# A column norm in a cross-attention kernel: one over the square root taken on a 128x8 tile, with four DMAs a batch, in place of Sqrt, Ln and Exp over 128x1024

## The chip, the cores and the metric

The kernel runs on 1 core of one Trainium2 chip. Times are microseconds (us) of device time. The program is one launch over all 32 batches; the median of three runs of the kernel before is the time to compare with.

## The reference

For each of 32 batches x is 128 channels by 1024 positions, and so is the context ctx. Cut to what matters:

```python
def attend(q, k, v):                                # x normalised over its last axis; ctx; ctx
    qh = softmax(Wq q, over the 64 of a head) / 8   # 8 heads of 64
    kh = softmax(Wk k, over the 1024 positions)
    out = Wo (context(kh, Wv v) applied to qh) + bo # 128 x 1024
    norm = max(sqrt(sum over the 128 channels of out * out), 1e-12)
    return out / norm * g * sqrt(128)
x = x + attend(layernorm(x), ctx, ctx)
x = x + layernorm(x) @ W.T + bias                   # W is 1024 x 1024, dequantised from 4 bits
```

The change concerns `norm`: 1024 numbers for a batch, one for each position. All values are fp32; most products are made of three passes of fp32r matmuls on a rounded part and a remainder (`_hi`, `_lo`).

## The kernel before

It is written engine by engine, in program order, with counting semaphores; nothing is scheduled by a compiler. Each engine runs `iteration(t)` for t from -1 to 33, and each iteration has eight slots, i = 0 to 7. Iterations 3 to 29 are a loop with registers, the others are written out. Iteration t works on several batches at once: it does the queries and the attention of batch t, the keys of batch t+1 (`keys`), the norm, the residual and the second layer norm of batch t-1 (`tail`), and the feed-forward product of batch t-2 (`feed`). So one iteration is one batch of throughput. In iteration 31 the keys are over, in iteration 32 the queries as well.

An engine executes its instructions in order, and an instruction whose semaphore isn't there yet holds everything behind it. In slot i, for the queries of part i of a batch (128 of the 1024 positions), the steps are

- PE (TensorE): `turn_q(i-2)` transposes part i-2, then `q_logit(i+1)`. In slots 3 to 6 `k_logit(0)` to `k_logit(3)` into the tile `kl`, in 4 to 7 `turn_k`. The feed-forward product (`ffn`) fills the room between. `squares(0)` and `squares(1)`, in slots 1 and 3, sum the squared output over the channels with a matrix of ones, so the sums come out alike on all 128 partitions, in one of two PSUM banks `tb` that all transposes share in turn.
- DVE (VectorE): `k_maximum(i-4)`, which needs the whole `kl`; then, for the queries, `q_total(i-1)`, `q_maximum(i)`, `q_reciprocal(i-1)`, `q_subtract(i)`, and `lo_q(i-2)`, the remainder after a transposition. In slot 4 also `normalise_x(0, 1)`, line 736, for the next batch.
- POOL (GpSimd): `scale_q(i-1)` multiplies the exponentials by one over their sum. `turn_q(i-1)` on PE, in the slot after, needs it.
- ACT (ScalarE): all exponentials and most copies out of PSUM.
- SP issues the large DMAs, in order: xa, xr, cx, and the store of the output.

The norm of batch t-1 before: DVE copies the two halves of the sums into `nrm` and takes the maximum with 1e-24 (line 743, slots 1 and 3). ACT takes the Sqrt in slot 3, with a table load ahead and one behind it (lines 604 and 605), and in slot 4 Ln (line 614) and Exp with scale -1 (line 649), which gives a first value `r0` of one over the norm. A Newton step sharpens it: POOL multiplies (line 901, slot 5), DVE does the rest in slot 5 (line 842). In slot 6 DVE multiplies the output `o1` by it (line 847), and POOL adds the residual (line 930).

Of the kernel before, what the change touches and what calls it, by code (L numbers as in the profile page):

```python
# [24 lines left out]
F32 = mybir.dt.float32  # L25
# [59 lines left out]
def build(nc, x, ctx_in, wq, wk, wv, wo, bo, g, w_q4, w_scale, f_bias, out):  # L85
# [6 lines left out]
    with ExitStack() as stack:  # L92
        def sb(name, shape, dt=F32):
            return stack.enter_context(nc.sbuf_tensor(name, shape, dt))
# [4 lines left out]
        def sem(name):  # L99
# [12 lines left out]
        g_neg, bg_neg = sb("g_neg", [P, 1]), sb("bg_neg", [P, 1])  # L112
        pow_half, eps_c = sb("pow_half", [P, 1]), sb("eps_c", [P, 1])
# [14 lines left out]
        r0 = scratch  # L128
# [48 lines left out]
        norm_done, ln_done, r0_done, xT_hi_done = sem("norm_done"), sem("ln_done"), sem("r0_done"), sem("xT_hi_done")  # L177
# [3 lines left out]
        xn_done, r_done, o_scaled = sem("xn_done"), sem("r_done"), sem("o_scaled")  # L181
# [4 lines left out]
        ve1_done, rs1_done, ve2_done, rs2_done, newton, x1_done, x1b_done = (  # L186
            sem("ve1_done"), sem("rs1_done"), sem("ve2_done"), sem("rs2_done"), sem("newton"), sem("x1_done"), sem("x1b_done"))
# [56 lines left out]
        def _(sp):  # L244
# [15 lines left out]
            def iteration(t):  # L260

                def value(v):
                    return v if isinstance(v, int) else sp.snap(v)

                row = {d: value((t + d) * P) for d in (1, -1, 2, -2) if live(t, d)}
                x_free, x1_used, c_turned, done = (value(v) for v in (2 * t + 2, t - 1, 2 * t + 4, 2 * t - 2))
                if live(t, 1) and not (isinstance(t, int) and t == -1):

                    until(sp, xn_lo_done, x_free)
                    sp.dma_start(xa[:], x_d[bass.ds(row[1], P), :]).then_inc(x_loaded, 16)  # L270
                if live(t, -1):

                    if isinstance(t, int) and t == 1:
                        until(sp, w_bits, 2 * UNITS)
                    until(sp, x1b_done, x1_used)
                    until(sp, xn1_done, x1_used)
                    sp.dma_start(xr[:], x_d[bass.ds(row[-1], P), :]).then_inc(res_loaded, 16)
                if live(t, 2):

                    until(sp, turned["cT"], c_turned)  # L280
                    sp.dma_start(cx[:], c_d[bass.ds(row[2], P), :]).then_inc(ctx_loaded, 16)
                if live(t, -2):

                    until(sp, result, done)
                    sp.dma_start(out_d[bass.ds(row[-2], P), :], x1b[:]).then_inc(stored, 16)
# [227 lines left out]
        def _(act):  # L513
# [9 lines left out]
            def iteration(t):  # L523
# [35 lines left out]
                def leave_out(half, delay):  # L559
                    wait(act, turned["ss"], 2, t, delay, half)  # L560
                    nc.scalar.activation(sq_hi[:], ob[:], ACT.Square, bias=bo_c[:]).then_inc(sq_hi_done, 1)
                    if half == 0:
                        wait(act, x1_done, 1, t, delay - 1, 1)
                    nc.scalar.activation(o1[:, half * HALF:(half + 1) * HALF], ob[:], ACT.Identity,  # L564
                                         bias=bg_neg[:], scale=g_neg[:]).then_inc(o1_done, 1)
# [13 lines left out]
                for i in range(SLOTS):  # L579
# [30 lines left out]
                    if i == 4 and tail:  # L610
                        wait(act, norm_done, 1, t, -1, 1)
                        wait(act, a_ready, 1, t, 0, 1)
                        wait(act, a_lo_done, 1, t, 0, 1)
                        nc.scalar.activation(r0[:], nrm[:], ACT.Ln).then_inc(ln_done, 1)
# [42 lines left out]
        def _(dve):  # L657
# [43 lines left out]
            def iteration(t):  # L701
# [37 lines left out]
                def copy_squares(half):  # L739
                    wait(dve, turned["ss"], 2, t, -1, half + 1)  # L740
                    if half == 0:
                        wait(dve, turned["xT"], 2, t, -2, 2)
                    nc.vector.tensor_scalar(nrm[:, half * HALF:(half + 1) * HALF], bank_of(t, "ss", half)[:],
                                            NORM_MIN * NORM_MIN, None, ALU.max).then_inc(taken["ss"], 1)

# [7 lines left out]
                for i in range(SLOTS):  # L753
# [13 lines left out]
                    if i in (1, 3) and tail:  # L767
                        copy_squares(i // 2)
# [67 lines left out]
                    if i == 5 and tail and not keys:  # L836
                        wait(dve, r0_done, 1, t, -1, 1)
                        nc.vector.tensor_tensor(nrm[:], nrm[:], r0[:], ALU.mult).then_inc(newton, 1)
                    if i == 5 and tail:

                        wait(dve, newton, 1, t, -1, 1)
# [17 lines left out]
        def _(pool):  # L859
# [13 lines left out]
            def iteration(t):  # L873
# [83 lines left out]
```

## Time and profile before

| | us |
|---|---|
| median of 3 runs | 1581.8 (1580.81 to 1583.97) |
| span of the profiled execution, first to last instruction | 1579.6 |
| TensorE busy in the span | 1515.5 |
| VectorE busy | 1300.3 |
| ScalarE busy | 1043.7 |
| GpSimd busy | 827.2 |

The profile describes one execution, and gives its span and not its time from outside. The median of the runs lies 2.2 us above that span, and this is counted as what lies around it. Busy times are of instructions; matmuls are pipelined and overlap by their records, so TensorE can be busy all the time at the pace of 0.23 us for one 128x512 matmul.

### The profile page before, as it was taken

The page shows a single profiled execution, that of the slowest core. Times are in us where ns is not written, and L with a number is a line of the kernel's source. Part 1 is how long each engine was busy: PE and PEld are TensorE (multiplying, and loading weights), DVE is VectorE, ACT ScalarE, POOL GpSimd, SP SyncE. Part 2 cuts the span into 40 slices and gives each one's busy share as a digit, 9 for nine tenths or more (in the row PEclk, how much of TensorE's full clock was granted, in tenths as well). Part 3 has the DMA queues.
Part 4 walks back from the last instruction along what each step waited for, and adds up shares of the span by engine and source line. Part 5 has one row for each costly group of instructions (what it writes and reads, how often), then busy time and mean ns, then how long its engine had stood idle before and what let it go on. Part 6 is the DMA issues. An engine that isn't in the chain of part 4 may idle for free.

```text
span 1579.6 us, 24199 instructions
## 1 busy us (share of the span) xinstructions
PE 1515.5 (96%) x7388; PEld 1156.8 (73%) x7388; DVE 1300.3 (82%) x2157; ACT 1043.7 (66%) x1686; POOL 827.2 (52%) x689
## 2 busy tenths in 40 slices
PE   5688999999999999999999999999999999999987
PEld 4455777777777777778777777777777787777765
DVE  6878888888888888888888898888889888888963
ACT  4357776666777666677766667766667776666742
POOL 3445555555455555545555554555555555555540
PEclk9999999999999999999999999999999999999988
DMA  3110111111101111110111111111111111111000
GB/s 115 34 40 27 39 43 51 42 53 53 40 27 53 41 52 53 42 48 30 53 40 53 53 40 41 39 53 40 53 53 40 40 40 53 40 53 53 14 33 35
DMA packets 23958, 71.13 MB, mean 45 GB/s; under 512 B 3712, under 2 KB 7296, under 8 KB 23936
## 3 DMA queue, kind: packets, MB, share of 16 engines
q1 hardware_dynamic: 22208, 69.28, 12.6%
q10 hardware_dynamic: 1728, 1.57, 0.3%
q8 instruction: 12, 0.20, 0.1%
q14 instruction: 10, 0.08, 0.0%
HBM read 54.07 MB, written 16.78 MB: 45 GB/s over the span
## 4 chain that ended last, share of the span: by engine, by line
PE 89%; DVE 5%; ACT 2%; issue 2%; POOL 1%; DMA 0%; SPq 0%; DVEq 0%
PE ob L396 13%; PE yb L236 7%; PE yb L238 7%; PE yb L237 7%; PE tb L349 7%; PE tb L340 7%; PE ob L236 4%; PE kl L236 4%; PE kl L238 4%; PE ob L238 4%; PE kl L237 4%; PE ob L237 4%; PE ql L236 3%; PE ql L238 3%; PE ql L237 3%; PE tb L357 3%
## 5 line engine op out<-in xcount | busy, mean ns | idle before, releaser
L879 POOL TENSOR_TENSOR qs<-qs,q_rz 128x512 f32<-128x512 f32 x256 | 267.6, 1045 | 398.2 <-DVE q_rz L721 397.3
L535 ACT ACTIVATE qs<-qs 128x512 f32<-128x512 f32 x256 | 162.6, 635 | 228.2 <-DVE qs L711 227.4
L530 ACT CAST qT_hi<-tb 128x512 fp32r<-128x512 f32 x256 | 150.5, 588 | 157.6 <-PE tb L340 157.6
L396 PE MATMUL ob<-kT,cT 128*128 128x512 f32 x512 | 240.3, 593 | 0.9 <-ACT o L564 0.9
L236 PE MATMUL yb<-wT_hi,xT_hi 128*128 128x512 f32 x504 | 221.3, 439 | 1.3 <-DVE x1b L751 0.8
L238 PE MATMUL yb<-wT_hi,xT_lo 128*128 128x512 f32 x504 | 201.3, 399 | 0.0
L237 PE MATMUL yb<-wT_lo,xT_hi 128*128 128x512 f32 x504 | 199.7, 396 | 0.0
L711 DVE TENSOR_TENSOR qs<-ql,q_max 128x512 f32<-128x512 f32 x256 | 176.4, 689 | 0.0
L717 DVE TENSOR_REDUCE q_rz<-qs 128x8 f32<-128x512 f32 x256 | 172.6, 674 | 3.7 <-ACT qs L535 2.6
L726 DVE TENSOR_TENSOR qT_lo<-tb,qT_hi 128x512 fp32r<-128x512 f32 x256 | 171.6, 670 | 4.6 <-ACT qT_hi L530 4.6
L706 DVE TENSOR_REDUCE q_max<-ql 128x8 f32<-128x512 f32 x256 | 174.0, 680 | 0.0
L731 DVE TENSOR_REDUCE k_nmax<-kl 128x1 f32<-128x1024 f32 x128 | 155.5, 1215 | 22.1 <-PE kl L238 22.1
L542 ACT ACTIVATE ek<-kl,k_nmax 128x1024 f32<-128x1024 f32 x128 | 143.9, 1124 | 26.5 <-DVE k_nmax L731 26.5
L340 PE MATMUL tb<-ident,qs 128*128 128x128 f32 x1024 | 154.3, 273 | 6.2 <-POOL qs L879 5.2
L340 PEld LDWEIGHTS tb<-ident,qs 128*128 128x128 f32 x1024 | 126.6, 141 | 43.8 <-POOL qs L879 8.8
L550 ACT COPY kT<-tb 128x512 f32<-128x512 f32 x256 | 136.6, 587 | 20.0 <-PE tb L349 20.0
L349 PE MATMUL tb<-ident,ek 128*128 128x128 f32 x1024 | 136.1, 276 | 11.8 <-ACT ek L542 11.2
L349 PEld LDWEIGHTS tb<-ident,ek 128*128 128x128 f32 x1024 | 112.7, 141 | 41.6 <-ACT ek L542 34.7
L396 PEld LDWEIGHTS ob<-kT,cT 128*128 128x128 f32 x512 | 92.0, 190 | 69.6 <-issue 64.4
L885 POOL TENSOR_TENSOR xn_lo<-xa,xn_hi 128x512 fp32r<-128x512 f32 x64 | 81.8, 1278 | 91.8 <-ACT xn_hi L571 91.8
L236 PE MATMUL ql<-wqT_hi,xn_hi 128*128 128x512 f32 x256 | 122.9, 480 | 0.0
L761 DVE TENSOR_TENSOR scratch<-kl,k_rz 64x512 f32<-64x512 f32 x64 | 44.1, 689 | 95.5 <-PE kl L404 94.5
(113 smaller groups left out, 3517.8 us busy)
## 6 DMA issues: line engine op xcount, KB each, us to landing
cx<-in_ctx_dram SPq DMA_DIRECT2D x32, 512.0 KB, 3.2
xa<-in_x_dram SPq DMA_DIRECT2D x32, 512.0 KB, 3.3
xr<-in_x_dram SPq DMA_DIRECT2D x32, 512.0 KB, 3.2
out_dram<-x1b SPq DMA_DIRECT2D x32, 512.0 KB, 2.6
xr<-in_L_ffn_weight_q_dram ACTq DMA_DIRECT2D x12, 128.0 KB, 2.1
bias_bc<-in_L_ffn_bias_dram SPq DMA_DIRECT2D x1, 512.0 KB, 6.0
xr<-in_L_ffn_weight_q_dram SPq DMA_DIRECT2D x4, 128.0 KB, 6.5
kT<-in_L_xattn_Wk_dram SPq DMA_DIRECT2D x1, 256.0 KB, 2.9
```

The costliest lines, as they stand in the source:

```text
L236: pe.matmul(dst, w_hi, m_hi, start=start, stop=False)
L237: pe.matmul(dst, w_hi, m_lo, start=False, stop=False)
L238: return pe.matmul(dst, w_lo, m_hi, start=False, stop=stop)
L340: mm = pe.transpose(bank[:, j * P:(j + 1) * P], qs[:, i % 4, j * P:(j + 1) * P], ident[:])
L349: mm = pe.transpose(bank[:, c * P:(c + 1) * P], ek[:, n * P:(n + 1) * P], ident[:])
L396: mm = pe.matmul(ob[:], cT[:, c, :], kT[:, c, :], start=(c == 0), stop=(c == NC - 1))
L535: nc.scalar.activation(qs[:, i % 4, :], qs[:, i % 4, :], ACT.Exp).then_inc(q_exp, 1)
L706: nc.vector.tensor_reduce(q_max[:, i % 2, :], heads(ql[i % 2][:]), AX_X, ALU.max).then_inc(q_max_done, 1)
L711: nc.vector.tensor_tensor(heads(qs[:, i % 4, :]), heads(ql[i % 2][:]), q_max[:, i % 2, :].unsqueeze(2).to_broadcast([P, HEADS, DH]), ALU.s ...
L717: nc.vector.tensor_reduce(q_rz[:, i % 4, :], heads(qs[:, i % 4, :]), AX_X, ALU.add).then_inc(q_sum_done, 1)
L726: nc.vector.tensor_tensor(qT_lo[at], bank_of(t, "qT", i)[:].rearrange("p (j n) -> p j n", j=JC), qT_hi[at], ALU.subtract).then_inc(taken[" ...
L879: nc.gpsimd.tensor_tensor(v, v, q_rz[:, i % 4, :].unsqueeze(2).to_broadcast([P, HEADS, DH]), ALU.mult).then_inc(q_scaled, 1)
```

## The change

The sums of squares are needed on one partition only, as all have the same. ACT copies partition 0 of them, in two halves of 1x512, into the first row of `nrm`. SP then writes that row to DRAM, reads it back as a tile `ss8` of 128x8, and, when DVE has taken the maximum and POOL has raised it to the power -0.5 (the operation that the kernel uses already on 128x1 for the layer norms), writes `ss8` to DRAM and reads it back as one row for all 128 partitions into `nrm`. Sqrt, Ln, Exp, both table loads and the Newton step are gone. The sign of the scale of `o1` changes, as the Newton step had given the negative.

```diff
+                if live(t, -1):                                        # SP, between the loads of xr and cx
+                    until(sp, taken["ss"], 2 * t)
+                    sp.dma_start(ss_d.rearrange("(o n) -> o n", o=1), nrm[0:1, :]).then_inc(ss_out, 16)
+                    until(sp, ss_out, 16 * t)
+                    sp.dma_start(ss8[:], ss_d.rearrange("(p k) -> p k", p=P)).then_inc(ss_in, 16)
+                    until(sp, rn_done, t)
+                    sp.dma_start(rn_d.rearrange("(p k) -> p k", p=P), ss8[:]).then_inc(rn_out, 16)
+                    until(sp, rn_out, 16 * t)
+                    sp.dma_start(nrm[:], rn_d.rearrange("(o n) -> o n", o=1).to_broadcast([P, N])).then_inc(rn_loaded, 16)
...
+                def copy_squares(half):                                # ACT
+                    wait(act, turned["ss"], 2, t, -1, half + 1)
+                    if half == 0:
+                        wait(act, turned["xT"], 2, t, -2, 2)
+                    nc.scalar.copy(nrm[0:1, half * HALF:(half + 1) * HALF], bank_of(t, "ss", half)[0:1, :]
+                                   ).then_inc(taken["ss"], 1)
...
-                    if i == 3 and tail:
-                        wait(act, taken["ss"], 2, t, -1, 2)
-                        nc.scalar.activation(nrm[:], nrm[:], ACT.Sqrt).then_inc(norm_done, 1)
-                        nc.scalar.preload_act_table_set("natural_log_exp_and_others")
+                    if i in (1, 3) and tail:
+                        copy_squares(i // 2)
...
-                        nc.scalar.activation(r0[:], nrm[:], ACT.Ln).then_inc(ln_done, 1)
...
-                        nc.scalar.activation(r0[:], r0[:], ACT.Exp, scale=-1.0).then_inc(r0_done, 1)
...
-                    if i in (1, 3) and tail:                           # DVE
-                        copy_squares(i // 2)
...
-                        nc.vector.scalar_tensor_tensor(out=nrm[:], in0=nrm[:], scalar=-2.0, in1=r0[:],
-                                                       op0=ALU.add, op1=ALU.mult).then_inc(r_done, 1)
+                    if i == 4 and tail:
+                        wait(dve, ss_in, 16, t, -1, 16)
+                        nc.vector.tensor_scalar(ss8[:], ss8[:], NORM_MIN * NORM_MIN, None, ALU.max).then_inc(ss_max, 1)
                     if i == 6 and tail:
-                        wait(dve, r_done, 1, t, -1, 1)
+                        wait(dve, rn_loaded, 16, t, -1, 16)
...
                 for i in range(SLOTS):                                 # POOL
-                    if i == 5 and tail and keys:
-                        wait(pool, r0_done, 1, t, -1, 1)
-                        nc.gpsimd.tensor_tensor(nrm[:], nrm[:], r0[:], ALU.mult).then_inc(newton, 1)
+                    if i == 4 and tail:
+                        wait(pool, ss_max, 1, t, -1, 1)
+                        nc.gpsimd.tensor_tensor(ss8[:], ss8[:], pow_half[:], ALU.pow).then_inc(rn_done, 1)
                     if i == 0 and q_old:
                         scale_q(7, -1)
                     if i > 0 and q:
                         scale_q(i - 1, 0)
```

How this moves the instructions of POOL, in the loop from slot 3 to slot 5. `qs<-qs,q_rz` is `scale_q`: the rows below hold those of part 3 and part 4. Before:

```order
L924 TENSOR_TENSOR a_lo<-scratch,a_hi 128x512 [waits a_hi_done]
L197 REGISTER_ALU
L879 TENSOR_TENSOR qs<-qs,q_rz 128x512 [waits q_rz_done]
L901 TENSOR_TENSOR nrm<-nrm,scratch 128x1024 [waits r0_done]
L197 REGISTER_ALU
L879 TENSOR_TENSOR qs<-qs,q_rz 128x512 [waits q_rz_done]
```

And in the changed kernel, where line 896 is the power on 128x8:

```order
L919 TENSOR_TENSOR a_lo<-scratch,a_hi 128x512 [waits a_hi_done]
L896 TENSOR_TENSOR ss8<-ss8,pow_half 128x8 [waits ss_max]
L200 REGISTER_ALU
L874 TENSOR_TENSOR qs<-qs,q_rz 128x512 [waits q_rz_done]
L200 REGISTER_ALU
L874 TENSOR_TENSOR qs<-qs,q_rz 128x512 [waits q_rz_done]
```

The multiplication of the Newton step stood behind the `scale_q` of part 3; the power stands ahead of it.

On DVE, in the loop from slot 4 into slot 6, before; `xa<-xa,mv1,rs1` is `normalise_x`, the last of slot 4, and line 842 the last of slot 5:

```order
L711 TENSOR_TENSOR qs<-ql0,q_max 128x512 [waits qT_turned,q_max_done]
L197 REGISTER_ALU
L736 TENSOR_SCALAR xa<-xa,mv1,rs1 128x512 [waits rs1_done]
L197 REGISTER_ALU
L731 TENSOR_REDUCE k_nmax<-kl 128x1 [waits k_logits]
L717 TENSOR_REDUCE q_rz<-qs 128x8 [waits q_exp]
L726 TENSOR_TENSOR qT_lo<-tb1,qT_hi 128x4x128 [waits qT_hi_done]
L197 REGISTER_ALU
L706 TENSOR_REDUCE q_max<-ql1 128x8 [waits q_logits]
L721 RECIPROCAL q_rz<-q_rz 128x8 [waits q_sum_done]
L711 TENSOR_TENSOR qs<-ql1,q_max 128x512 [waits qT_turned,q_max_done]
L842 SCALAR_TENSOR_TENSOR nrm<-nrm,scratch 128x1024 [waits newton]
```

The same place of the changed kernel, where line 838 is the maximum on 128x8, the last of slot 4:

```order
L720 TENSOR_TENSOR qs<-ql0,q_max 128x512 [waits qT_turned,q_max_done]
L200 REGISTER_ALU
L745 TENSOR_SCALAR xa<-xa,mv1,rs1 128x512 [waits rs1_done]
L838 TENSOR_SCALAR ss8<-ss8 128x8 [waits ss_in]
L200 REGISTER_ALU
L740 TENSOR_REDUCE k_nmax<-kl 128x1 [waits k_logits]
L726 TENSOR_REDUCE q_rz<-qs 128x8 [waits q_exp]
L735 TENSOR_TENSOR qT_lo<-tb1,qT_hi 128x4x128 [waits qT_hi_done]
L200 REGISTER_ALU
L715 TENSOR_REDUCE q_max<-ql1 128x8 [waits q_logits]
L730 RECIPROCAL q_rz<-q_rz 128x8 [waits q_sum_done]
L720 TENSOR_TENSOR qs<-ql1,q_max 128x512 [waits qT_turned,q_max_done]
```

A small instruction that waits for the second DMA has come in at the end of slot 4, behind `normalise_x`; the large ones of lines 743 and 842 are gone from slots 1, 3 and 5.

SP's queue in the loop of the changed kernel, from the load of xr to that of cx:

```order
L280 DMA xr<-in_x_dram 128x1024
L284 DMA ss_rows<-nrm 1x1024 [waits ss_taken]
L200 REGISTER_ALU
L286 DMA ss8<-ss_rows 128x8 [waits ss_out]
L288 DMA rn_rows<-ss8 128x8 [waits rn_done]
L290 DMA nrm<-rn_rows 128x1024 [waits rn_out]
L200 REGISTER_ALU
L294 ISA [waits cT_turned]
L294 DMA cx<-in_ctx_4096_dram 128x1024
```

The four DMAs stand between the two loads, and each waits for what the one before it, or POOL, has made.

## Rows read from the trace of the kernel before

**Rows 1.** The page's head, and its part 1: busy time of TensorE.

```profile
span 1579.6 us, 24199 instructions
...
PE 1515.5 (96%) x7388; PEld 1156.8 (73%) x7388; DVE 1300.3 (82%) x2157; ACT 1043.7 (66%) x1686; POOL 827.2 (52%) x689
```

**Rows 2.** Two whole iterations: us, busy PE PEld DVE ACT POOL, clock, DMA share, GB/s.

```profile
701.17:747.46 46.29, 46.29 (x230) 35.55 (x229) 39.38 (x66) 32.20 (x53) 25.56 (x21) 1.00 0.13 45
747.46:793.70 46.24, 46.24 (x229) 35.55 (x228) 39.32 (x66) 32.14 (x53) 25.56 (x21) 1.00 0.13 45
```

**Rows 3.** Waits of PE: total us, times, longest.

```profile
PE tb L349 <- ACT ek L542: 11.2, 8, 2.8
...
PE tb L340 <- POOL qs L879: 5.2, 6, 2.6
```

**Rows 4.** Timeline of PE in one iteration: start us, us, what.

```profile
723.31 0.40 PE L238 MATMUL kl<-c_hi,wkT_lo 128*128 128x512 f32 x1
...
729.76 0.60 PE L340 MATMUL tb<-ident,qs 128*128 128x128 f32 x4
...
746.56 0.60 PE L340 MATMUL tb<-ident,qs 128*128 128x128 f32 x4
```

**Rows 5.** Timeline of DVE in the same iteration.

```profile
720.81 0.69 DVE L743 TENSOR_SCALAR nrm<-tb 128x512 f32<-128x512 f32 x1
...
724.06 1.21 DVE L731 TENSOR_REDUCE k_nmax<-kl 128x1 f32<-128x1024 f32 x1
...
727.63 0.19 DVE L721 RECIPROCAL q_rz<-q_rz 128x8 f32<-128x8 f32 x1
...
728.36 0.87 DVE L736 TENSOR_SCALAR xa<-xa,mv,rs 128x512 f32<-128x512 f32 x1
...
739.15 1.67 DVE L847 TENSOR_TENSOR o<-o,nrm 128x1024 f32<-128x1024 f32 x1
```

**Rows 6.** Timeline of DVE in iteration 1, line 736, POOL idle beside it.

```profile
102.59 0.54 DVE L736 TENSOR_SCALAR xa<-xa,mv,rs 128x512 f32<-128x512 f32 x1
```

**Rows 7.** Timeline of POOL in the iteration of rows 4.

```profile
727.90 1.04 POOL L879 TENSOR_TENSOR qs<-qs,q_rz 128x512 f32<-128x512 f32 x1 [2.60 <-DVE q_rz L721]
...
743.33 1.04 POOL L879 TENSOR_TENSOR qs<-qs,q_rz 128x512 f32<-128x512 f32 x1
```

**Rows 8.** Timeline of ACT in the iteration of rows 4.

```profile
720.81 0.62 ACT L599 CAST a_hi<-scratch 128x512 fp32r<-128x512 f32 x1
```

**Rows 9.** Groups by line and form: busy us, mean ns, idle before.

```profile
L591 ACT COPY scratch<-ob 128x512 f32<-128x512 f32 x32 | 18.2, 570 | 0.0
...
L896 POOL TENSOR_TENSOR rs<-ve,pow_half 128x1 f32<-128x1 f32 x64 | 35.1, 549 | 5.0
...
L894 POOL TENSOR_TENSOR ve<-mv,eps_c 128x1 f32<-128x1 f32 x64 | 12.2, 191 | 71.8 <-DVE mv L802 71.8
```

**Rows 10.** DMA issues: count, KB each, median us to landing.

```profile
xr<-in_x_dram SPq DMA_DIRECT2D x32, 512.0 KB, 3.2
...
out_dram<-x1b SPq DMA_DIRECT2D x32, 512.0 KB, 2.6
...
xr<-in_L_ffn_weight_q_dram ACTq DMA_DIRECT2D x12, 128.0 KB, 2.1
...
bias_bc<-in_L_ffn_bias_dram SPq DMA_DIRECT2D x1, 512.0 KB, 6.0
...
bo_c<-in_L_xattn_bo_dram SPq DMA_DIRECT2D x1, 0.5 KB, 4.9
```

**Rows 11.** Timeline of ACT and of DVE in iteration 31.

```profile
1510.27 0.63 ACT L535 ACTIVATE qs<-qs 128x512 f32<-128x512 f32 x1 [2.14 <-DVE qs L711]
...
1524.11 1.22 DVE L847 TENSOR_TENSOR o<-o,nrm 128x1024 f32<-128x1024 f32 x1
```

**Rows 12.** Timeline of DVE in iteration 32.

```profile
1545.43 0.69 DVE L743 TENSOR_SCALAR nrm<-tb 128x512 f32<-128x512 f32 x1 [0.82 <-PE tb L425]
...
1553.23 1.23 DVE L847 TENSOR_TENSOR o<-o,nrm 128x1024 f32<-128x1024 f32 x1
```

More of the change, by code:

```diff
@@ L111, in build @@
         bo_c, g_c = sb("bo_c", [P, 1]), sb("g_c", [P, 1])
-        g_neg, bg_neg = sb("g_neg", [P, 1]), sb("bg_neg", [P, 1])
-        pow_half, eps_c = sb("pow_half", [P, 1]), sb("eps_c", [P, 1])
+        g_c8, bg_c8 = sb("g_c8", [P, 1]), sb("bg_c8", [P, 1])
+        ss8 = sb("ss8", [P, N // P])
+        ss_d = nc.dram_tensor("ss_rows", (N,), F32, kind="Internal").ap()
+        rn_d = nc.dram_tensor("rn_rows", (N,), F32, kind="Internal").ap()
+        pow_half, eps_c = sb("pow_half", [P, N // P]), sb("eps_c", [P, 1])
         xa = sb("xa", [P, N])
@@ L127, in build @@
         a_n = scratch[:, HID:2 * HID].rearrange("p (j o) -> p j o", j=JC)
-        r0 = scratch
         a_hi, a_lo = sb("a_hi", [P, JC, P], F32R), sb("a_lo", [P, JC, P], F32R)
@@ L185, in build @@
         q_scaled, xn_lo_done, c_lo_done, a_lo_done, sq_lo_done = sem("q_scaled"), sem("xn_lo_done"), sem("c_lo_done"), sem("a_lo_done"), sem("sq_lo_done")
-        ve1_done, rs1_done, ve2_done, rs2_done, newton, x1_done, x1b_done = (
-            sem("ve1_done"), sem("rs1_done"), sem("ve2_done"), sem("rs2_done"), sem("newton"), sem("x1_done"), sem("x1b_done"))
+        ve1_done, rs1_done, ve2_done, rs2_done, x1_done, x1b_done = (
+            sem("ve1_done"), sem("rs1_done"), sem("ve2_done"), sem("rs2_done"), sem("x1_done"), sem("x1b_done"))
         def wait(eng, semaphore, per, t, delay, n):
@@ L564, in leave_out @@
                     nc.scalar.activation(o1[:, half * HALF:(half + 1) * HALF], ob[:], ACT.Identity,
-                                         bias=bg_neg[:], scale=g_neg[:]).then_inc(o1_done, 1)
+                                         bias=bg_c8[:], scale=g_c8[:]).then_inc(o1_done, 1)
+                def copy_squares(half):
[4 more added lines that the diff above has]
+                                   ).then_inc(taken["ss"], 1)
                 def split_xn(half, delay):
@@ L589, in iteration @@
                         wait(act, m_ready, 1, t, 0, 1)
-                        wait(act, r_done, 1, t, -2, 1)
                         nc.scalar.copy(m_s[:], ob[:]).then_inc(m_copied, 1)
@@ L609, in iteration @@
                         copy_c(i - 5)
[L610 to L613, printed above, removed]
-                        nc.scalar.activation(r0[:], nrm[:], ACT.Ln).then_inc(ln_done, 1)
                     if i in (5, 6) and keys:
@@ L646, in iteration @@
                         leave_out(0, 0)
-                    if i == 4 and tail:
-                        wait(act, ln_done, 1, t, -1, 1)
-                        nc.scalar.activation(r0[:], r0[:], ACT.Exp, scale=-1.0).then_inc(r0_done, 1)
                     if i == 5 and keys:
@@ L667, in _ @@
             dve.wait_ge(small_loaded, 64)
-            nc.vector.tensor_scalar(g_neg[:], g_c[:], -math.sqrt(C), None, ALU.mult).then_inc(s_gneg, 1)
+            nc.vector.tensor_scalar(g_c8[:], g_c[:], math.sqrt(C), None, ALU.mult).then_inc(s_gneg, 1)
             nc.vector.tensor_scalar(w_s2, w_s, 2.0 / 15.0, None, ALU.mult).then_inc(smalls_set, 1)
             dve.wait_ge(s_gneg, 1)
-            nc.vector.tensor_tensor(bg_neg[:], bo_c[:], g_neg[:], ALU.mult).then_inc(smalls_set, 1)
+            nc.vector.tensor_tensor(bg_c8[:], bo_c[:], g_c8[:], ALU.mult).then_inc(smalls_set, 1)
             dve.wait_ge(smalls_set, 3)
@@ L737, in normalise_x @@
                                             ).then_inc(xn_done, 1)
[L739 to L744, printed above, removed]
                 def finish(half, delay):
@@ L835, in iteration @@
                         normalise_x(0, 1)
[L836 to L841, printed above, removed]
-                        nc.vector.scalar_tensor_tensor(out=nrm[:], in0=nrm[:], scalar=-2.0, in1=r0[:],
-                                                       op0=ALU.add, op1=ALU.mult).then_inc(r_done, 1)
+                    if i == 4 and tail:
+                        wait(dve, ss_in, 16, t, -1, 16)
+                        nc.vector.tensor_scalar(ss8[:], ss8[:], NORM_MIN * NORM_MIN, None, ALU.max).then_inc(ss_max, 1)
                     if i == 6 and tail:
-                        wait(dve, r_done, 1, t, -1, 1)
+                        wait(dve, rn_loaded, 16, t, -1, 16)
                         wait(dve, o1_done, 2, t, -1, 2)
```

7 lines of the change are left out of this document (4 added, 3 removed).

## Prediction

> **What bounds the kernel now.** I read the page first: TensorE is busy for 1515.5 us of a span of 1579.6 [rows 1]. A busy share alone proves little with pipelined matmuls, so the windows view comes next, over two whole iterations of the loop: TensorE is busy for 46.29 of 46.29 us and for 46.24 of 46.24, at the full clock, while DVE has 39.4, ACT 32.2 and POOL 25.6 us of work [rows 2]. So nothing that is removed from those three can shorten an iteration; an iteration ends when TensorE has issued its own work. Then the waits of PE: after iteration 1 and before iteration 31 it has none. Of those at the ends, some the change can reach: for ek, 11.2 us in 8 waits with a longest of 2.8, which falls in iteration 1 behind the table loads, and for the scaled queries, 5.2 us in 6 [rows 3]. In the loop only a new wait can matter. So the question is what of TensorE's input comes later, and by how much.
>
> **What falls away.** ACT loses two table loads and three passes over 1024 columns, DVE one such pass and two of 512, POOL one of 1024. In the loop all this lies beside a full TensorE and is worth nothing by itself. It pays at the two ends only, below.
>
> **The new order in slot 4.** POOL waits for the maximum of DVE, takes the power, and only then runs `scale_q` of part 3. Queued behind it is what `turn_q` of slot 5 transposes, and behind that, on PE, everything. Before, that `scale_q` ran at 727.90 for 1.04 us, ended at 728.94, and PE used it at 729.76: 0.82 us of room [rows 4, 7]. Now I build the new chain from the event that starts it, the end of `k_logit(0)` on PE, 723.31 + 0.40 = 723.71 [rows 4]. For a handoff from one engine to another I take 0.08 us everywhere, the time from the end of the reciprocal, 727.63 + 0.19, to POOL's start at 727.90 [rows 5, 7].
>
> - `k_maximum(0)` stood at 724.06, with DVE busy before. With line 743 out of slot 3, 0.69 us, DVE is there earlier and waits for PE: 723.79, so 0.27 earlier [rows 5].
> - `normalise_x` then starts at 728.36 - 0.27 = 728.09. It took 0.87 us with POOL at work on `scale_q`; the same instruction took 0.54 at a place of iteration 1 with POOL idle [rows 5, 6]. POOL now waits for DVE, so 0.54: the end is 728.63.
> - The maximum on 128x8: 0.19 us, by the reciprocal of the same shape in those rows. 728.82.
> - The power D, then `scale_q` of 1.04 us, each after a handoff or directly: 728.90 + D + 1.04 = 729.94 + D. PE can start at 730.02 + D, where it started at 729.76.
>
> So PE waits 0.26 + D in each iteration. The wait can't be absorbed: its chain starts at a matmul and ends at a matmul of the same iteration, and PE's own work between the two fills the time fully.
>
> **How long D is.** The trace has this power on 128x1 alone: 0.549 us, beside 0.191 for an addition of the same shape, so the power costs 0.358 more [rows 9]. If all of that is a fixed cost, eight columns take about 0.55. If all of it is paid for each column, they take 0.549 + 7 x 0.358 = 3.06. No row tells the two apart; the only row of this operation lies at one column, and a part of its extra is surely the arithmetic of that column. I take half as fixed: D = 0.55 + 7 x 0.18 = 1.81. The price of the wait is then 2.07 us; at the ends 0.81 and 3.32.
>
> A rule speaks against my choice. The Trainium skill, GPSIMD Engine Reference, section 3.1 (elementwise, cycle accounting), has about 2.6 cycles at 1.2 GHz for each element of a two-input operation. If the power kept to it, seven more columns would cost under 0.02 us, and the sum would be that of the cheap power below. No run here shows it yet.
>
> **The four DMAs.** ACT copies the second half after a_hi, which ends at 720.81 + 0.62 = 721.43; with 0.57 for the copy, 722.00 [rows 8, 9]. The trace has no transfer of 4 KB in the loop. From below the nearest is 2.1 us (128 KB), stores of 512 KB land after 2.6 and loads of that size after 3.2; from above there are 4.9 for 0.5 KB and 6.0 for the broadcast of the bias, both at the start with other transfers queued [rows 10]. I take 2.6 for a store, 2.1 for the small load. The tile is there at 722.08 + 2.6 + 0.08 + 2.1 = 726.86, and DVE asks for it at 728.63: 1.77 us of room. With 4.9 twice it comes at 731.96, and 3.3 us are added in each iteration; it just fits with 3.2 each.
> Behind the power come a store of 2.6 and the broadcast, 3.2 by the loads of its size: 728.90 + D + 0.08 + 2.6 + 0.08 + 3.2 = 734.86 + D. Its user stood at 739.15 and moves with PE's wait, to 739.41 + D [rows 5]; the pass of line 842 ahead of it is gone, worth at most what DVE doesn't then wait for PE. So some 4 us of room, with any D. Even with 4.9 and 6.0 it would be late by 0.5 us, and `scale_q` at 743.33 to 744.37 behind it has 2.2 us until PE at 746.56 [rows 4, 7]. SP's next load, of cx, is asked for in slot 6 and isn't delayed. I cost this half at nothing.
>
> **The ends.** Iterations 2 to 30, 29 of them, pay the full wait.
> Iteration 1: the wait of 2.8 us for the first exponential of the keys shrinks, as the Sqrt and its tables stood ahead of it, but most of that goes into the wait for the power. Net -0.5 us (-1.7 with the cheap power, +0.7 with the dear one), an estimate from these two rows.
> Iteration 31: here DVE and not PE is behind. The copy stands after an exponential at 1510.27, now 0.69 earlier: it ends at 1509.58 + 0.63 + 0.57 = 1510.78 [rows 11]. Then 0.08 + 2.6 + 0.08 + 2.1 to the tile, 0.08 + 0.19 + 0.08 + 1.81 to the power's end, 0.08 + 2.6 + 0.08 + 3.2 + 0.08 to the product: 1523.84, against 1524.11. So -0.3 (-1.5, +1.0).
> Iteration 32: nothing lies beside. From the sums at 1545.43: 0.57 for the copy, and the same steps, 13.63 us in all: 1559.06, against 1553.23 before. That is +5.8 (+4.6, +7.1) [rows 12].
>
> **The sum.** 29 x 2.07 = 60.0; -0.5 - 0.3 + 5.8 = +5.0; together +65.0. The span becomes 1579.6 + 65.0 = 1644.6, and with the 2.2 us that the median lies above the span, 1646.8. Forecast: 1647 us, slower by 4.1%.
>
> **The rivals.**
> - Cheap power, D = 0.55 (the rule above): 29 x 0.81 = 23.5, ends -1.7 - 1.5 + 4.6 = +1.4. Total +24.9, 1607 us. For it speaks that a first column may carry all of a call's cost; against it that the addition, with the same call, takes only 0.191.
> - Dear power, D = 3.06: 29 x 3.32 = 96.3, ends +8.8. Total +105.1, 1687 us.
> - Late transfers: with 4.9 us for each of the first two, DVE stalls for 3.3 more: 29 x 3.3 = 96 on top, 1743 us. The rows of 4.9 and 6.0 are of the start, with a queue full; the loop's have none ahead.
> - Faster, or the same: PE doesn't wait, as the chain from `k_maximum(0)` to POOL closes up by more than 0.81 us even at D = 0.55; that is the point from which it decides. Then the loop costs nothing, iteration 1 gives back up to 2.8 and iteration 31 1.5, and iteration 32, with 2.1 for both stores, still takes 3.6: about 1581. If 4 of the 5.2 us of waits for scaled queries [rows 3] went too, it would be 1577. Against it: all pieces of that chain are instructions in one queue, each with a row.
>
> **How the numbers follow.** A measurement of this kernel tells about 0.2% from no change, 3.2 us. Chances: the middle case, D between 1.1 and 2.5, 0.43; cheap 0.25; dear 0.18; late transfers 0.08; no wait 0.06, half of it faster. The range takes in the cheap and the dear power, 1600 to 1690, and leaves out the late transfers and the case without a wait, 0.14; the rest up to 0.2 is for sizes beyond these ends. All cases but that with no wait are slower: slower 0.94, same 0.03, faster 0.03.
>
> **What would show it.** PE waits for `qs` of POOL, some 2 us, once an iteration, at the first transposition of slot 5, and an iteration takes some 48.3 us. POOL's line 896 has the length D; its idle time ahead ends with DVE's maximum and not with the DMA. DVE doesn't sit idle for `ss8`. `normalise_x` in slot 4 takes 0.54. PE waits for nothing else in the loop. In iteration 32 the product comes some 13.6 us after the sums instead of 7.8. The forecast is wrong if line 896 is far from 1.8 us, if the small transfers take over 3.2 us each, or if PE's wait isn't in slot 5.

## The result, and the profile after

The changed kernel takes 1697.26 us (median of 4 runs, 1694.21 to 1700.53) against 1581.98 (4 runs, 1580.81 to 1583.97): a ratio of 1.0733, 95% interval 1.072 to 1.0746. The forecast was 1647, range 1600 to 1690: the direction was right, the loss nearly twice as large and above the range. The profiled execution's span grew by 117.3 us.

The page's head and its part 1, of the kernel after, answering to [rows 1]:

```profile
span 1696.9 us, 24133 instructions
...
PE 1548.8 (91%) x7388; PEld 1181.4 (70%) x7388; DVE 1236.7 (73%) x2091; ACT 902.5 (53%) x1590; POOL 809.5 (48%) x691
```

DVE, ACT and POOL lost 64, 141 and 18 us of work and the span grew all the same. TensorE does the same 7388 matmuls, yet is busy for 33 us more: something beside waiting slows it. Its waits after (total us, times, longest), for [rows 3]:

```profile
PE tb L353 <- POOL qs L874: 60.3, 31, 2.9
PE tb L437 <- POOL sq_lo L884: 32.0, 23, 1.8
...
PE tb L362 <- ACT ek L555: 7.8, 7, 1.8
```

The first line is the forecast wait: once an iteration, for the scaled queries. The second, for the low half of the squares (`lo_squares`), was not forecast. The third shows the wait of iteration 1 shrunk, as expected.

SP's load of `xa` is issued at the same point of each iteration, so the distance of two issues is an iteration's length. Timeline of SP, after:

```profile
860.21 0.34 SPq L273 DMA_DIRECT2D xa<-in_x_dram  x1
...
911.69 0.34 SPq L273 DMA_DIRECT2D xa<-in_x_dram  x1
...
959.94 0.34 SPq L273 DMA_DIRECT2D xa<-in_x_dram  x1
```

Iterations come in three lengths: 48.25 us (as here the second), 49.9, and 51.5 (the first). Before, all were within 46.26 to 46.30 in the loop's middle. Three things fill the difference.

**The pause for the power.** Timeline of DVE, POOL and PE at the seam of slots 4 and 5, answering to [rows 4, 5, 7]:

```profile
731.98 0.54 DVE L745 TENSOR_SCALAR xa<-xa,mv,rs 128x512 f32<-128x512 f32 x1
...
732.43 0.16 DVE L838 TENSOR_SCALAR ss<-ss 128x8 f32<-128x8 f32 x1
732.68 1.65 POOL L896 TENSOR_TENSOR ss<-ss,pow_half 128x8 f32<-128x8 f32 x1 [6.02 <-DVE ss L838]
...
734.29 1.04 POOL L874 TENSOR_TENSOR qs<-qs,q_rz 128x512 f32<-128x512 f32 x1
...
735.46 0.66 PE L353 MATMUL tb<-ident,qs 128*128 128x128 f32 x4 [1.94 <-POOL qs L874]
```

The chain is the one that was built in the prediction: `normalise_x` at 0.54, the maximum, the power with `scale_q` queued behind it, then TensorE, which waited for 1.94 us.

**The seam of two POOL passes.** In slot 1 POOL runs `c_lo` and right behind it the addition of `x1b`, 2.4 us each, and DVE scales the four sums of the exponentials (L823, 128x4), an old instruction that the change doesn't touch. The seam is the place between the two passes. Timeline after, in an iteration of 49.9 us and then in one of 48.3 us:

```profile
710.56 1.04 POOL L874 TENSOR_TENSOR qs<-qs,q_rz 128x512 f32<-128x512 f32 x1 [0.23 <-DVE q_rz L730]
...
711.45 1.04 ACT L632 CAST c_hi<-cx 128x1024 fp32r<-128x1024 f32 x1
...
712.57 2.39 POOL L909 TENSOR_TENSOR c_lo<-cx,c_hi 128x1024 fp32r<-128x1024 f32 x1 [0.97 <-ACT c_hi L632]
...
714.92 2.40 POOL L912 TENSOR_TENSOR x1b<-xr,bias_bc 128x1024 f32<-128x1024 f32 x1
714.97 2.38 DVE L823 TENSOR_SCALAR k_sum<-k_sum 128x4 f32<-128x4 f32 x1
...
721.35 1.26 POOL L884 TENSOR_TENSOR sq_lo<-sq,sq_hi 128x512 fp32r<-128x512 f32 x1 [1.39 <-ACT sq_hi L574]
...
722.66 0.50 PE L437 MATMUL tb<-sq_hi,ones_r 128*128 128x512 f32 x1 [1.38 <-POOL sq_lo L884]
```

```profile
813.99 2.40 POOL L909 TENSOR_TENSOR c_lo<-cx,c_hi 128x1024 fp32r<-128x1024 f32 x1 [0.97 <-ACT c_hi L632]
...
816.35 0.15 DVE L823 TENSOR_SCALAR k_sum<-k_sum 128x4 f32<-128x4 f32 x1
...
816.35 2.42 POOL L912 TENSOR_TENSOR x1b<-xr,bias_bc 128x1024 f32<-128x1024 f32 x1
```

The same 128x4 scaling takes 0.15 us where it starts together with POOL's second pass, and 2.38 where it comes 0.05 later: then it ends only with that pass. In all 21 iterations of the loop with a wait for `sq_lo` it came 0.03 to 0.44 us after the second pass had begun, and ended within 0.03 us of that pass's end. No wait is recorded, only a long instruction. Everything behind it on DVE comes later, so do the squares' halves on ACT and POOL, and in slot 2 TensorE waits for `sq_lo`: such an iteration is 1.62 us longer. The same place before:

```profile
710.16 1.04 POOL L879 TENSOR_TENSOR qs<-qs,q_rz 128x512 f32<-128x512 f32 x1 [1.81 <-DVE q_rz L721]
...
711.17 2.41 POOL L914 TENSOR_TENSOR c_lo<-cx,c_hi 128x1024 fp32r<-128x1024 f32 x1
...
713.00 0.60 DVE L823 TENSOR_SCALAR k_sum<-k_sum 128x4 f32<-128x4 f32 x1
713.52 2.44 POOL L917 TENSOR_TENSOR x1b<-xr,bias_bc 128x1024 f32<-128x1024 f32 x1
```

There DVE came during `c_lo` and had 0.52 us in hand until the second pass began; it ended at the seam. DVE comes equally late in both kernels: 5.98 us after TensorE's first squares matmul of the iteration (at 707.02 before, at 708.99 after). POOL's pair starts 4.15 us after that matmul before, 3.58 after. With line 743 gone from DVE's slot 1, the reduction, the reciprocal and `scale_q(0)` come earlier (`scale_q(0)` starts 3.14 us after that matmul before, 1.57 after), so POOL is free earlier and now waits 0.97 for the cast `c_hi` behind ACT's new small copy. The pair moved up by 0.57 against 0.52 in hand, and the outcome is decided by hundredths. That the lost pass is what moved the pair is read from these rows; no run puts line 743 back.

**The clock.** Windows of the kernel after (columns: stretch, us, busy PE PEld DVE ACT POOL, granted clock, DMA share, GB/s), around the pause of one iteration of 51.5 us and, last, behind that of the iteration of 735:

```profile
779.00:783.00 4.00, 4.00 (x23) 3.30 (x23) 3.52 (x8) 2.67 (x5) 0.40 (x1) 1.00 0.00 0
783.00:785.30 2.30, 0.46 (x2) 0.02 (x1) 1.80 (x2) 0.61 (x2) 2.25 (x2) 1.00 0.03 2
785.30:788.00 2.70, 2.62 (x13) 2.34 (x14) 1.33 (x4) 1.93 (x4) 0.00 (x0) 0.73 0.40 146
788.00:791.00 3.00, 3.00 (x15) 2.41 (x14) 0.71 (x2) 0.64 (x2) 1.04 (x1) 0.67 0.12 44
791.00:795.00 4.00, 4.00 (x24) 3.29 (x23) 2.55 (x4) 3.61 (x8) 1.28 (x1) 1.00 0.00 0
735.40:740.00 4.60, 4.54 (x28) 3.97 (x29) 2.02 (x4) 3.06 (x6) 1.04 (x1) 1.00 0.35 114
```

Before the pause the clock is full, 2.4 GHz. Behind it the two stretches of 0.73 and 0.67 are mixtures: TensorE ran at 1.2 GHz for about 3.4 us (2 x (2.70 x 0.27 + 3.00 x 0.33)), and then at the full clock again. That costs 1.6 to 1.7 us. Behind an equally long pause at 735 it did not happen. Windows of 1 us over the whole loop show it 18 times after (the expectations of e1 and e5 count 17), and not once in the loop before.

**Where the 117.3 us went.** Up to iteration 2 (issue of `xa` at 152.14 instead of 153.11) -1.0. From there over 28 iterations, 1414.3 us instead of 1295.8, +118.5; that is 28 pauses of 1.98, 55.4, and 1.62 each for 21 waits for `sq_lo` and 18 stretches of half clock, 34.0 and 29.2: 118.6. The rest, iterations 30 to 32, -0.2, in which one more pause lies.

### The profile page after: what moved, and what is told of

The parts are those of the page before. It is cut to its first block, busy times and chain, and to the rows that moved or that the text cites. A ratio compares the mean times of both kernels' runs of the same rounds, so it can differ in the third digit from the quotient of the medians.

```text
span 1696.9 us, 24133 instructions
## 1 busy us (share of the span) xinstructions
PE 1548.8 (91%) x7388; PEld 1181.4 (70%) x7388; DVE 1236.7 (73%) x2091; ACT 902.5 (53%) x1590; POOL 809.5 (48%) x691
## 3 DMA queue, kind: packets, MB, share of 16 engines
q10 hardware_dynamic: 1728, 1.57, 0.3%
## 4 chain that ended last, share of the span: by engine, by line
PE 30%; issue 30%; DVE 18%; POOL 14%; DMA 5%; ACT 3%; SPq 0%; POOLq 0%; DVEq 0%
DMA xa<-in_x_dram 5%; PE ob L409 4%; POOL qs L874 4%; POOL sq_lo L884 4%; DVE q_rz L726 3%; PE tb L353 3%; PE tb L362 2%; PE yb L239 2%; PE yb L240 2%; PE yb L241 2%; DVE o L842 2%; DVE k_nmax L740 2%; POOL a_lo L919 2%; PE tb L370 2%; DVE qs L720 2%
## 5 line engine op out<-in xcount | busy, mean ns | idle before, releaser
L239 PE MATMUL yb<-wT_hi,xT_hi 128*128 128x512 f32 x504 | 228.0, 452 | 1.3 <-DVE x1b L753 0.8
L240 PE MATMUL yb<-wT_lo,xT_hi 128*128 128x512 f32 x504 | 205.6, 408 | 0.0
L362 PEld LDWEIGHTS tb<-ident,ek 128*128 128x128 f32 x1024 | 121.1, 143 | 29.5 <-ACT ek L555 12.0
L896 POOL TENSOR_TENSOR ss<-ss,pow_half 128x8 f32<-128x8 f32 x32 | 52.7, 1648 | 175.4 <-DVE ss L838 175.4
```

What stands on the lines that cost most here:

```text
L239: pe.matmul(dst, w_hi, m_hi, start=start, stop=False)
L240: pe.matmul(dst, w_hi, m_lo, start=False, stop=False)
L362: mm = pe.transpose(bank[:, c * P:(c + 1) * P], ek[:, n * P:(n + 1) * P], ident[:])
```

## The experiments

One theory stood at the start: the pause for the power is the forecast one; the extra 52 us come from the missed seam and from the clock, and the clock falls only behind the long pause. Its rivals: that the seam's delay comes from the power or the pause (then they go together), and that the small copies on ACT, not DVE's 128x4 scaling, delay `sq_lo`. The kernel before had a median of 1581.27 in the runs beside the first four kernels below and 1580.82 in those beside the last four.

**e1_power_behind: the power behind `scale_q(3)`.**

```diff
                 for i in range(SLOTS):
-                    if i == 4 and tail:
-                        wait(pool, ss_max, 1, t, -1, 1)
-                        nc.gpsimd.tensor_tensor(ss8[:], ss8[:], pow_half[:], ALU.pow).then_inc(rn_done, 1)
...
                         scale_q(i - 1, 0)
+                    if i == 4 and tail:
+                        wait(pool, ss_max, 1, t, -1, 1)
+                        nc.gpsimd.tensor_tensor(ss8[:], ss8[:], pow_half[:], ALU.pow).then_inc(rn_done, 1)
```

> The changed kernel with one edit: POOL's power stands behind the scaling of part 3 instead of ahead of it. Everything else, the four DMAs too, is kept. Theory 1: the pause of 1.92 us at the transposition of part 3 comes from this order alone, and the 17 stretches at half clock in the loop (1.7 us each) follow from that pause. Then both are gone, 57 + 29 us; the waits for sq_lo (23 of 1.4 us, with their restart some 34 us) stay, as another cause makes them: 1582 + 34 + about 0 at the ends, 1610 to 1620. Theory 2: the waits for sq_lo follow from the pause as well: then 1580 to 1586. Theory 3: the round trip through DRAM is what is late: then the pause goes over to another place and the time stays over 1650.

Measured: 1607.72 us (1605.84 to 1611.81), 1.0175 of before (1.0159 to 1.019), 90 us less than the changed kernel. Waits of PE:

```profile
PE tb L437 <- POOL sq_lo L884: 32.9, 24, 1.8
...
PE tb L353 <- POOL qs L874: 1.4, 2, 1.2
```

The waits for the queries are gone from the loop and those for `sq_lo` are all there: the two are independent. No stretch of half clock is left in the loop, although the waits for `sq_lo`, of some 1.4 us each, are. Iterations take 46.14 or 47.77 us. The time lies 2 us below the expected range, which put the ends at nothing: against the kernel before, the part ahead of iteration 2 is 4.3 us shorter and the part behind iteration 29 3.4.

**e2_no_small_scaling: DVE's 128x4 scaling out.** The factor 1/8 goes into ACT's copy of `pT`, which becomes a multiplication of the same length.

```diff
-                            nc.scalar.copy(pT[:].rearrange("p (j a o) -> p j a o", j=JC, a=2)[:, :, a, :],
-                                           bank[:].rearrange("p (j o) -> p j o", j=JC)).then_inc(p_copied, 1)
+                            nc.scalar.mul(pT[:].rearrange("p (j a o) -> p j a o", j=JC, a=2)[:, :, a, :],
+                                          bank[:].rearrange("p (j o) -> p j o", j=JC), 1.0 / math.sqrt(DH)).then_inc(p_copied, 1)
...
-                    if i == 1 and q:
-                        wait(dve, k_exp, 4, t, 0, 4)
-                        nc.vector.tensor_scalar(k_sum8[:], k_sum[:], math.sqrt(DH), None, ALU.mult).then_inc(k_sum8_done, 1)
```

> The changed kernel with one edit: the scaling of 128x4 numbers by 8 on DVE (line 823) is gone, the factor 1/8 is put into the copy of pT before the loop. Theory 1: PE waits for sq_lo because this small instruction can't start while POOL works on a 128x1024 tensor, misses the gap between two of them by some hundredths, and holds all of DVE for 2.2 to 2.4 us. Then the 23 waits for sq_lo go, and no more: 1697 - 34 = 1663, 1657 to 1668, with the pause of 1.92 us and the half clock stretches kept. Theory 2: the waits for sq_lo come from the new copy on ACT or from the load of xa: then nothing changes, 1692 to 1700.

Measured: 1647.28 us (1646.91 to 1647.79), 1.0417 (1.0401 to 1.0433). Waits of PE:

```profile
PE tb L353 <- POOL qs L871: 60.3, 31, 2.9
```

The pauses are unchanged to the tenth, and the waits for `sq_lo` are gone from the loop (2 of 1.0 us each are left outside it). So the scaling on DVE is their cause, and the copies on ACT, which are all still there, don't make them alone. The gain is 50 us, more than was expected, where 34 stood to be had from the waits: the half clock now falls in only 8 iterations of the loop, not 18, though each pause is as long as before. Iterations take 48.25 or 49.85 us; (18 - 8) x 1.62 is 16, and 34 + 16 = 50.

**e5_multiply_for_power: the power's place without its length.** The power becomes a multiplication of the same shape, so that this kernel does not compute the norm.

```diff
-                        nc.gpsimd.tensor_tensor(ss8[:], ss8[:], pow_half[:], ALU.pow).then_inc(rn_done, 1)
+                        nc.gpsimd.tensor_tensor(ss8[:], ss8[:], pow_half[:], ALU.mult).then_inc(rn_done, 1)
```

> The changed kernel with the power on 128x8 replaced by a multiplication of the same shape at the same place; the norm is then not computed. The multiplication should take some 0.20 us where the power takes 1.65. Theory 1 (the pause is the sum of the chain, and its length sets whether the clock falls): the pause shrinks from 1.92 to about 0.47 us in each of 29 iterations, the stretches at half clock are gone, the waits for sq_lo stay: 1697 - 29 x 1.45 - 29 = 1626, 1618 to 1634. Theory 2 (the clock falls for another reason, the DMA bursts or the shorter wait before it): 17 such stretches stay: about 1655.

Measured: 1621.92 us (1616.32 to 1627.45), 1.0244 (1.0226 to 1.0262). Its group of line 896 (busy us, mean ns, idle before) and two waits of PE:

```profile
L896 POOL TENSOR_TENSOR ss<-ss,pow_half 128x8 f32<-128x8 f32 x32 | 6.6, 206 | 180.2 <-DVE ss L838 180.2
```

```profile
PE tb L437 <- POOL sq_lo L884: 34.9, 25, 1.8
PE tb L353 <- POOL qs L874: 15.6, 31, 1.5
```

The pause is 0.48 us instead of 1.92; the operation is shorter by 1.648 - 0.206 = 1.44, exactly what the pause lost. Placed there, even a multiplication costs 0.48. No stretch of half clock is in the loop, so with the power the clock's loss belongs to the long pause.

**e3_both: e1 and e2 together,** their diffs as above:

```diff
+                    if i == 4 and tail:
+                        wait(pool, ss_max, 1, t, -1, 1)
+                        nc.gpsimd.tensor_tensor(ss8[:], ss8[:], pow_half[:], ALU.pow).then_inc(rn_done, 1)
...
-                        nc.vector.tensor_scalar(k_sum8[:], k_sum[:], math.sqrt(DH), None, ALU.mult).then_inc(k_sum8_done, 1)
```

> Both edits: the power behind the scaling of part 3, and no small scaling on DVE. Theory 1 (the two causes are separate and add up, and the DMAs cost nothing in the loop): the loop is at TensorE's own pace of 46.27 us an iteration, nothing waits, and only the ends differ from the kernel before, by -3 to +2 us: 1578 to 1584. Theory 2 (the DMAs or the new copies cost something that the two waits hid): over 1590.

Measured: 1569.69 us (1568.72 to 1570.73), 0.9925 (0.9912 to 0.9939): faster than before by 0.75%. SP's issues of `xa`:

```profile
885.75 0.34 SPq L273 DMA_DIRECT2D xa<-in_x_dram  x1
...
931.90 0.34 SPq L273 DMA_DIRECT2D xa<-in_x_dram  x1
```

All iterations of the loop take 46.14 us, none waits. Of the 11.6 us that the span lost, 5.8 lie ahead of iteration 2, 4.3 of them in iteration 1 (43.64 us instead of 47.90), where the Sqrt and its table loads stood ahead of the first exponential; 3.9 in 28 iterations of the loop; 2.0 behind them. That is more than was expected.

**e4_before_no_small_scaling: the same edit as e2 in the kernel before.** Was the small scaling a cost there already?

```diff
-                        nc.vector.tensor_scalar(k_sum8[:], k_sum[:], math.sqrt(DH), None, ALU.mult).then_inc(k_sum8_done, 1)
```

> The kernel before with one edit: no scaling of 128x4 numbers by 8 on DVE (line 823), the factor 1/8 in the copy of pT. There this instruction took 0.58 us, as it came 0.5 us ahead of the gap between two large instructions of POOL. Theory 1 (it costs only where it misses that gap, and TensorE sets the pace): no change, 1579 to 1583. Theory 2 (the 11.6 us that e3_both is below the kernel before come from this edit): 1570.

Measured: 1580.38 us (1578.43 to 1583.15), 1.0 (0.9988 to 1.0012). It was not: the gain of e2 is the change's own loss taken back, and e3's lead over before comes from the change, not from the scaling.

**e7_copy_behind_cast: ACT's first small copy behind the cast `c_hi`.** That lets `c_lo` start earlier still. If the relative place of POOL's pair and DVE's scaling decides, it must now miss in every iteration.

```diff
-                    if i in (1, 3) and tail:
+                    if i == 3 and tail or i == 1 and tail and not keys:
                         copy_squares(i // 2)
...
                         nc.scalar.copy(c_hi[:], cx[:]).then_inc(c_hi_done, 1)
+                    if i == 1 and tail and keys:
+                        copy_squares(0)
```

> The changed kernel with one edit in slot 1 of ACT: the first copy of the sums of squares (0.57 us) stands behind the cast c_hi instead of ahead of it. So POOL's c_lo starts and ends some 0.54 us earlier, while DVE comes to its small scaling at the same time as now. Theory 1 (a gap between two instructions of POOL, just missed): now the gap is past in every iteration; the small scaling lasts some 1.8 us and never 0.15, and PE waits for sq_lo in 29 or 30 iterations instead of 23, but only some 0.85 us each instead of 1.39. Time 1680 to 1695. Theory 2 (ACT's copy itself makes sq_lo late): the waits for sq_lo are gone, about 1663 or less.

Measured: 1701.28 us (1694.31 to 1702.73), 1.0759 (1.0742 to 1.0775). Timeline and waits of this kernel:

```profile
703.71 2.40 POOL L911 TENSOR_TENSOR c_lo<-cx,c_hi 128x1024 fp32r<-128x1024 f32 x1 [0.50 <-ACT c_hi L632]
...
706.06 2.41 POOL L914 TENSOR_TENSOR x1b<-xr,bias_bc 128x1024 f32<-128x1024 f32 x1
706.66 1.83 DVE L825 TENSOR_SCALAR k_sum<-k_sum 128x4 f32<-128x4 f32 x1
```

```profile
PE tb L437 <- POOL sq_lo L886: 29.2, 31, 1.4
```

DVE comes 0.60 behind the start of the second pass and is held for the rest of it, 1.83: a miss in each iteration, a wait of TensorE in each, each 0.4 to 0.5 shorter than after's, as DVE is free 0.55 sooner. The mechanism did what it must, and with no copy of ACT's ahead of the cast `c_hi` the waits are in every iteration, so that copy doesn't make them; the median lay 6 us above what was expected. The trace is of the fastest run, 1694.31, with 17 stretches of half clock in the loop and a mean granted clock of 0.975. The three other runs have 0.970 or 0.971; by an estimate, 0.0045 of 1700 us, that is some 8 us of clock lost in addition, about the 7 us by which the median lies above the traced run.

**e8_last_on_chip: e3, and iteration 32 without DMAs.** There nothing hides the four transfers. DVE takes the maximum and the reciprocal on 128x512 and ACT the Sqrt, as nothing else has work.

```diff
-                if live(t, -1):
+                if live(t, -1) and not last(t):
...
+                        nc.vector.tensor_scalar(nrm[:, half * HALF:(half + 1) * HALF], bank_of(t, "ss", half)[:],
+                                                NORM_MIN * NORM_MIN, None, ALU.max).then_inc(taken["ss"], 1)
+                        wait(dve, taken["ss"], 2, t, -1, half + 1)
+                        nc.vector.reciprocal(nrm[:, half * HALF:(half + 1) * HALF], nrm[:, half * HALF:(half + 1) * HALF]
+                                             ).then_inc(last_rec, 1)
...
+                        nc.scalar.activation(nrm[:, h], nrm[:, h], ACT.Sqrt).then_inc(last_root, 1)
```

> Kernel e3_both with iteration 32 changed: no DMAs, there DVE takes the maximum and the reciprocal of each half on all partitions and ACT the Sqrt, as nothing lies beside the last norm. In e3_both the product comes 10.1 us after the sums. Now: maximum 0.7, reciprocal of 128x512 between 0.7 and 4 us (no row), Sqrt 0.6 with its table loaded before: 2.2 to 5.5 us. The table load of 1.3 us falls into idle time. Expected 4.6 to 7.9 us less than e3_both: 1562 to 1566. Rival: the reciprocal is slow enough (over 7 us) to eat it: 1570 or more.

Measured: 1563.64 us (1563.08 to 1564.55), 0.9887 (0.9872 to 0.9902), the fastest of all. Timeline of DVE and ACT in its iteration 32, for [rows 12]:

```profile
1532.33 0.69 DVE L779 TENSOR_SCALAR nrm<-tb 128x512 f32<-128x512 f32 x1 [0.82 <-PE tb L439]
...
1533.06 3.35 DVE L782 RECIPROCAL nrm<-nrm 128x512 f32<-128x512 f32 x1
...
1536.44 0.63 ACT L627 ACTIVATE nrm<-nrm 128x512 f32<-128x512 f32 x1 [4.99 <-DVE nrm L782]
...
1537.17 1.23 DVE L854 TENSOR_TENSOR o<-o,nrm 128x1024 f32<-128x1024 f32 x1 [0.22 <-ACT nrm L627]
```

From the sums to the product 4.84 us; in e3 it was 10.7, before 7.8.

**e10_two_passes_back: e3, and two passes of 1024 columns on ACT in slot 4,** in-place copies of `pT` that compute nothing. Is the shorter iteration of e3, 46.14 for 46.27, what ACT's lost work gave?

```diff
+                    if i == 4 and tail and keys:
+                        wait(act, a_ready, 1, t, 0, 1)
+                        nc.scalar.copy(pT[:], pT[:]).then_inc(spare_done, 1)
...
+                    if i == 4 and tail and keys:
+                        wait(act, spare_done, 2, t, -1, 1)
+                        nc.scalar.copy(pT[:], pT[:]).then_inc(spare_done, 1)
```

> Kernel e3_both with two copies of a 128x1024 tile onto itself on ACT in slot 4 of iterations 1 to 30, at the places where Ln and Exp stood and about as long (1.06 us each); nothing uses them anew. e3_both ran the loop at 46.14 us an iteration, the kernel before at 46.27. Theory 1 (those 0.13 us come from ACT, whose exponentials of the keys came a little late for PE): the iteration goes back to 46.27, and iteration 1, 4.3 us shorter in e3_both, gives back 1 to 2 us: 1574 to 1577. Theory 2 (they come from DVE or POOL, which lost passes as well): the iteration stays at 46.14, 1570 to 1571.

Measured: 1571.63 us (1570.03 to 1572.4), 0.9933 (0.992 to 0.9947); the loop's iterations stay at 46.16. So it is not these two passes of ACT. The traces point to DVE's pass of line 842, the last of slot 5. Behind it the maximum of slot 6 started 28.47 us after the first squares matmul of the iteration; in e3, without the pass, it starts after 28.18, and its exponential ends 0.28 us sooner. At the transposition of `ek` that needs it TensorE, until then 0.04 us ahead of the kernel before, gains 0.10 more. No run takes that pass out alone.

## Why the prediction was wrong, step by step

- **What bounds the kernel** held but for 0.13 us: work taken off ACT, DVE and POOL shortened no iteration by more than that (e3).
- **The new order in slot 4** held. It forecast a wait of 0.26 + D. With the measured D of 1.65 that is 1.91; the trace has 1.91 to 1.94, and 1.77 in iteration 2. e5 moves D and the wait follows one for one; e1 takes the order away and the wait is gone.
- **How long D is**: 1.81 was taken, 1.648 measured. A group of the kernel after (busy us, mean ns, idle before), for [rows 9]:

```profile
L896 POOL TENSOR_TENSOR ss<-ss,pow_half 128x8 f32<-128x8 f32 x32 | 52.7, 1648 | 175.4 <-DVE ss L838 175.4
```

  With 0.549 at one column [rows 9] it is (1.648 - 0.549) / 7 = 0.157 us for each further column. The Trainium skill (GPSIMD Engine Reference, section 3.1) has about 2.6 cycles at 1.2 GHz per element of a two-input operation; the power takes 0.157 us here, by an estimate some 190 such cycles, so for this operation the trace disagrees. The multiplication of e5, 0.206 at eight columns, has no such price.
- **The sum for the loop**, 60.0 us for the wait, is borne out: the undisturbed iteration is 48.26 us (48.3 forecast), 1.98 more than the 46.28 before, and 29 x 1.98 = 57.4.
- **The four DMAs** were rightly costed at nothing in the loop. Issues of the kernel after (count, KB, median us to landing), for [rows 10]:

```profile
nrm<-rn_rows SPq DMA_DIRECT2D x32, 512.0 KB, 3.5
...
ss<-ss_rows SPq DMA_DIRECT2D x32, 4.0 KB, 1.5
...
rn_rows<-ss SPq DMA_DIRECT2D x32, 4.0 KB, 1.4
```

  The small transfers took 1.2 to 1.5 us, where 2.6 and 2.1 were taken. DVE never waited for `ss` in the loop.
- **The ends**: +5.0 forecast, -3 measured (-1.0 ahead of iteration 2, and -0.2 less the 2.0 of a pause behind iteration 29). In iteration 32 the product comes 10.3 us after the sums, where 13.6 were forecast: the short transfers. Timeline of ACT, SP and DVE there, after:

```profile
1660.81 0.58 ACT L584 COPY nrm<-tb 1x512 f32<-1x512 f32 x1 [0.88 <-PE tb L438]
1661.41 0.24 SPq L284 DMA_DIRECT2D ss_rows<-nrm  x1
1662.62 0.33 SPq L286 DMA_DIRECT2D ss<-ss_rows  x1
...
1666.12 0.32 SPq L288 DMA_DIRECT2D rn_rows<-ss  x1
...
1671.09 1.22 DVE L842 TENSOR_TENSOR o<-o,nrm 128x1024 f32<-128x1024 f32 x1 [6.73 <-DMA nrm<-rn_rows]
```

- **What failed** is the step "In the loop all this lies beside a full TensorE and is worth nothing by itself", with its consequence that "PE waits for nothing else in the loop". The passes that fell away move their neighbours. DVE's slot 1 lost a pass, POOL's pair moved up by 0.57 us, and an untouched 128x4 instruction that had 0.52 in hand missed the gap in 21 of 28 iterations: 34 us. That the missed seam makes the waits is shown by e2 and, with the sign turned, e7. A sign of it stood in the trace before: the rows of that scaling lasted 0.16 to 2.4 us for the same four columns, and 0.32 to 0.67 in the loop.
- **A term that was missing**: a pause of TensorE was priced at its length. In 18 iterations the clock cost another 1.62, 29 us. e5 (pauses of 0.48) and e1 (of some 1.4, in slot 2) have none in the loop. 17 of the 18 fell in iterations that also had the wait for `sq_lo`; in e2, without those waits, the pause alone did it 8 times, later in the loop in every fourth iteration; in e7, with both in each iteration, 17 times. Why some pauses bring it and others don't stays open.
- **The whole**: 57.4 for the pauses, -3.2 at the ends, 34.0 for the missed seams and 29.2 for the clock make 117.4, against 117.3 measured. None of the forecast's own three signs of being wrong came: the power took 1.65 us, the small transfers 1.2 to 1.5, and the pause stood in slot 5. The loss lay in what it left out.

e2's 1647.28 us equals the forecast, but by cancellation: 8 stretches of half clock in the loop, +13, stand against ends 9 us better than forecast and pauses 2.6 us cheaper. It is no confirmation of the sum.

## What to carry to other kernels

When a change takes work off engines that don't bound the kernel, read which instructions of the other engines move relative to each other, above all small DVE instructions beside long POOL passes, and how far each is from the next pass; a group whose durations differ tenfold for one shape marks such a place. Put what waits for another engine behind, not ahead of, the instruction that TensorE waits for: here the one move was worth 90 us, and the idea of the change was a gain, of 0.8% (e3) and 1.1% (e8), only after it and the second fix. At the last iteration, where nothing hides a transfer, the long computation on the chip beat four DMAs.

## What the runs showed of the hardware

- A DVE scaling of 128x4 beside POOL passes of 128x1024 took 0.15 us when it began together with the second pass and up to 2.40 when it came just behind its start; it holds DVE meanwhile, and shows as duration. The Trainium skill (GPSIMD Engine Reference, section 8, key points) says that GpSimd shares its SBUF interfaces with VectorE, with contention for DVE instructions in a 2-port mode or with two SBUF inputs. The trace agrees that there is contention, and here it lasts for the rest of one POOL instruction: 1.83 us in e7 and 2.38 in the kernel after. That this scaling runs in such a mode no row shows.
- POOL's power took 0.55 us on one column of 128 partitions and 0.157 more for each further one; a multiplication of 128x8 0.206 us in all.
- With a pause of 1.92 us in each iteration of 48 to 51 us, TensorE came down to 1.2 GHz for about 3.4 us in 18 of 28 iterations; with pauses of 0.48 us (e5) in none.
- DVE's reciprocal on 128x512 took 3.35 us, the maximum of that shape 0.69.
